# Five gathers of down weights ahead of GpSimd's first multiplication, and the token stream loaded behind them

### What is the reference?

```python
def _int4_block_qdq(w):                      # blocks of BLK = 16 along a row
    wb = w.reshape(out, C // BLK, BLK)
    s = jnp.maximum(jnp.max(jnp.abs(wb), axis=-1, keepdims=True) / 7.0, 1e-08)
    q = jnp.round(jnp.clip(wb / s, -8.0, 7.0)) * s
...
def _quant_w(w, reorder_index, select_num):  # w[:, reorder_index], then _int4_block_qdq
...
x = x + tanh(g_xattn) * xattn(layernorm(x), ctx, ctx, Wq, bq, Wk, bk, Wv, bv, gamma)
h = layernorm(x)                             # x, h: (32, 64, 512)
A, g = _quant_act(h, ri_in, 128)
gate, up = A @ _quant_w(w_gate).T * g, A @ _quant_w(w_up).T * g     # w_gate, w_up: (1376, 512)
Am, gm = _quant_act(silu(gate) * up, ri_mid, 128)
x = x + tanh(g_ffn) * (Am @ _quant_w(w_down).T * gm)                # w_down: (512, 1376)
```

### What was edited?

GpSimd issues the down gathers 0 to 4 (not 0 to 2) ahead of its first multiplication, and gathers 5 to 10 behind multiplications 0 to 5 (not 3 to 10 behind 0 to 7). Of the attention constants, pieces 0 and 1 (not 0 to 2) are set ahead of the first gather, pieces 2 to 10 behind multiplications 6 to 14 (before: 3 to 9 behind 8 to 14, and 10 behind the gate/up regathers). The sync engine waits for all down gathers, not for the gate/up gathers, before it loads the stream; the stores of gate/up items still follow the stream in its order.

```diff
+        DOWN_LEAD = 5
...
-            sp.wait_ge(gu_gathered[1], NT * 16)
+            sp.wait_ge(down_gathered, IT * 16)
             for t in range(TILES):
                 sp.dma_start(X[:, t * N:(t + 1) * N], x[t * P:(t + 1) * P, :]).then_inc(x_loaded, 16)
             for it in range(IT):
...
-            for k in range(3):
+            for k in range(2):
                 attention_constants(k)
             pool.wait_ge(small_loaded, 48)
             gather_gu(0)
             gather_gu(1)
-            for it in range(3):
+            for it in range(DOWN_LEAD):
                 gather_down(it)
             for k, (w, r, b0, nb) in enumerate(w_items):
                 pool.wait_ge(w_scaled, k + 1)
                 nc.gpsimd.tensor_tensor(blk(w), blk(w), bc(wr[0:r, b0:b0 + nb], nb), ALU.mult).then_inc(w_divided, 1)
-                if k + 3 < IT:
-                    gather_down(k + 3)
-                elif k - 5 < 11:
+                if k + DOWN_LEAD < IT:
+                    gather_down(k + DOWN_LEAD)
+                elif k >= 6:
                     pool.wait_ge(w_divided, k + 1)
-                    attention_constants(k - 5)
+                    attention_constants(k - 4)
             pool.wait_ge(gu_stored, 16 * IT)
             for it in range(IT):
                 regather_gu(it)
-            attention_constants(10)
             pool.wait_ge(ln_scales, 1)
```

### What did one profiled run look like?

One profiled execution on the slowest core, in us unless ns is written; L12 is line 12 of the kernel. 1 busy time (PEld: TensorE's weight loads), 2 busy tenths in 40 slices (PEclk: granted clock), 3 DMA queues, 4 the chain that ended last, 5 costly groups with the idle time before them and its releaser, 6 DMA issues.

```text
span 753.7 us, 13391 instructions
## 1 busy us (share of the span) xinstructions
PE 621.8 (82%) x4492; PEld 357.5 (47%) x4492; DVE 615.0 (82%) x1105; ACT 370.4 (49%) x484; POOL 326.4 (43%) x340
## 2 busy tenths in 40 slices
PE   2543387898989898766999999999999369999996
PEld 2432263455555554553555555555545135554553
DVE  1989897699999998987888887888785778888882
ACT  1655488899999998763232213121321124343331
POOL 7877503455555554452311211121110157777751
PEclk9655599999999999998999999999999769999999
DMA  6972811222222222282300000000000001111122
GB/s 243 371 313 77 299 38 29 59 72 78 69 78 68 78 69 59 66 243 93 113 1 0 0 0 0 0 0 0 1 29 1 0 0 57 57 57 56 57 71 70
DMA packets 36344, 55.99 MB, mean 74 GB/s; under 512 B 6368, under 2 KB 20704, under 8 KB 36304
## 3 DMA queue, kind: packets, MB, share of 16 engines
q1 hardware_dynamic: 31648, 37.19, 15.7%
q0 software_dynamic: 4656, 18.29, 6.9%
HBM read 30.94 MB, written 18.22 MB: 65 GB/s over the span
## 4 chain that ended last, share of the span: by engine, by line
PE 38%; DVE 29%; issue 12%; ACT 8%; POOL 5%; DMA 5%; SPq 2%; DVEq 1%; POOLq 0%; ACTq 0%
PE PS L1012 20%; PE PS L1082 9%; DVE H L1519 4%; DVE mixed L1493 3%; POOL H L563 2%; ACT H L1211 2%; DVE XG L1835 2%; SPq L439 2%; DVE XG L1836 2%; PE PS L1069 1%; DMA H<-h_blk 1%; DVE w_gu L1442 1%; PE PS L822 1%; PE PS L797 1%; ACT PS L1342 1%
## 5 line engine op out<-in xcount | busy, mean ns | idle before, releaser
L1012 PE MATMUL PS<-w_gu,mixed 128*128 128x464 f16 (+1 forms) x1152 | 229.7, 359 | 4.7 <-DVE mixed L1720 2.6
L1012 PEld LDWEIGHTS PS<-w_gu,mixed 128*128 128x128 f16 x1152 | 112.1, 98 | 113.6 <-issue 8.0
L1082 PE MATMUL PS<-w_down,qa_all 128*128 128x512 f16 (+1 forms) x352 | 106.1, 383 | 3.6 <-DVE mixed L1875 2.5
L588 POOL TENSOR_TENSOR H<-H 128x1024 f16<-128x1024 f32 x32 | 75.7, 2365 | 61.3 <-ACT H L1217 57.4
L1493 DVE TENSOR_REDUCE mixed<-PS 128x2 f32<-128x1024 f32 x64 | 77.9, 1218 | 12.4 <-PE PS L822 7.5
L638 POOL TENSOR_TENSOR qa_all<-qa_all,a_blk 128x512 f32<-128x512 f32 x15 | 15.9, 1057 | 144.4 <-DVE qa_all L1641 144.4
L1297 ACT ACTIVATE mixed<-PS,sc 128x464 f32<-128x464 f32 (+1 forms) x48 | 30.6, 638 | 86.4 <-PE PS L1012 86.4
L1211 ACT ACTIVATE H<-PS 128x1024 f32<-128x1024 f32 x64 | 65.7, 1027 | 14.4 <-PE PS L847 13.6
L1217 ACT CAST H<-H 128x1024 f16<-128x1024 f32 x64 | 67.1, 1048 | 1.5
L1082 PE MATMUL PS<-w_down,mixed 128*128 128x512 f16 (+1 forms) x176 | 67.4, 383 | 0.0
L866 PEld LDWEIGHTS PS<-mixed,H 128*128 128x128 f16 x1536 | 53.1, 98 | 27.6 <-issue 23.5
(11 more groups left out here) (215 smaller groups left out, 1180.3 us busy)
## 6 DMA issues: line engine op xcount, KB each, us to landing
H<-h_blk SPq DMA_DIRECT2D x192, 32.0 KB, 1.9
wt_scratch<-H SPq DMA_DIRECT2D x10, 512.0 KB, 9.2
H<-in_x SPq DMA_DIRECT2D x16, 256.0 KB
qa_all<-in_ctx_in SPq DMA_DIRECT2D x16, 256.0 KB, 2.7
x_scratch<-H SPq DMA_DIRECT2D x16, 256.0 KB, 2.0
xt_scratch<-H SPq DMA_DIRECT2D x16, 256.0 KB, 3.6
xg<-x_scratch SPq DMA_DIRECT2D x16, 256.0 KB, 2.7
out_y<-xg SPq DMA_DIRECT2D x16, 256.0 KB, 2.0
```

Of the source, the lines that this page charges most:

```text
L588: nc.gpsimd.tensor_tensor(p_lo[slot], p32[half], p_hi[slot], ALU.subtract).then_inc(p_lower_ready[half], 1)
L1012: last = nc.tensor.matmul(PS[:, 2 * w + slot, 0:w_n], a[u][:, jt * P:(jt + 1) * P], b[:, cc:cc + w_n], start=(k == 0), stop=(k == 3 * NT - 1))
L1082: last = nc.tensor.matmul(PS[:, 6 + u, :], a[u][0:r, it * P:(it + 1) * P], b[0:r, it * N:(it + 1) * N], start=(it == 0 and k == 0), stop=( ...
```

### What were the times without the change?

| | |
|---|---|
| median of 3 runs | 750.38 us (749.84 to 753.34) |
| profiled execution | 755.53 us, its span 753.7 us |
| busy in the span | PE 621.8 us, DVE 615.0 us, ACT 370.4 us, POOL 326.4 us |
| mean granted TensorE clock | 0.926 |
| DMA | 55.99 MB in the span |
| last down-weight gather issued by GpSimd | 43.83 us |
| first tile's attention projection starts | 90.07 us |

### What did the forecast say?

VectorE was taken to set the pace in the first 90 us: minus 4.0 us for its waits, minus 0.5 for the first gather, 0.2 back for the late multiplication, minus 4.3 in all: 746.1 us, range 743.9 to 749.2.

### Faster or slower?

Change in run time: -0.47%.

The changed kernel takes 747.89 us (median of 19 runs), the kernel before 751.16 us beside it: ratio 0.9953, 95% interval 0.9938 to 0.9967, or 2.5 to 4.7 us less. The profiled execution has a span of 748.7 us against 753.7. That difference of 5.0 us is not the gain itself: by the first attention projection the changed kernel is 3.74 us ahead.

What follows compares the result with a forecast made beforehand.

Steps and rivals of the forecast that it cites:

- The likeliest case given: Whole kernel: faster by more than half a per cent, chance 0.58.
- the case of within half a per cent: Whole kernel: time within half a per cent of the kernel before, chance 0.35.
- minus 4.0 us from VectorE's three waits: Weight quantisation, first 90 us: VectorE's waits of 3.53, 0.28 and 0.18 us for down weights all go, minus 4.0 us.
- the first gather 0.5 us earlier: GpSimd's start: the memset said to release its first gather moves behind it, another 0.5 us off.
- VectorE's slack: First multiplication about 0.5 us late on GpSimd; VectorE's slack mostly swallows it, leaving about 0.2 us off the gain.
- moving the stream costs nothing: Behind 43 us: stream and stores need 23 us at 419 GB/s, until 66 us, ahead of regathers near 69 us.
- The forecast's way to a slower kernel: At 280 GB/s stores end near 78 us, regathers start 5 us later, TensorE waits: about 753 us; slower, chance 0.07.

### Why was the prediction right, and where its steps missed?

**The main cause.** The changed kernel is 0.47% faster (ratio 0.9953, 0.9938 to 0.9967) because GpSimd issues its last gather of down weights at 38.06 us instead of 43.83. VectorE, whose work leads to the first attention projection, then never stands still for down weights: its waits of 3.53, 0.28 and 0.18 us are gone. With five gathers ahead of the first multiplication and nothing else changed, the kernel took 746.94 us, ratio 0.9941 (0.9922 to 0.9960), and reached the first attention projection at 86.32 us; the whole change reached it at 86.33 us, the kernel before at 90.07.

**The forecast.** 746.1 us with a range of 743.9 to 749.2 was forecast against 750.38, a drop of 4.3 us; 747.89 against 751.16 was measured, a drop of 3.3 us by the medians and 3.5 by the ratio. The time lies inside the range. The likeliest case given (0.58) was faster by over half a per cent; the measured 0.47% lies just outside it, in the case of within half a per cent (0.35), and its interval reaches into both.

**Right: minus 4.0 us from VectorE's three waits.** The largest term of the forecast was that VectorE's three waits for down weights would all go. They did, 3.99 us together. The transposes were expected to wait for ScalarE's last gate/up copy, near 45 us: they started at 45.85 us, released by it, with 3.86 us of idle time ahead of them. The lead is large enough that this copy is the limit, not the gather.

**Wrong: the first gather 0.5 us earlier.** The forecast took off 0.5 us because a memset, named in the profile as what released GpSimd's first gather after 0.56 us of idle time, was moved away. The gather starts at 4.29 us instead of 4.45, and even those 0.16 us are not the memset's: the gather waits for three small loads, as does ScalarE's first instruction, and starts 0.90 us behind the latter in both kernels (3.55 and 4.45 us before, 3.39 and 4.29 in the changed kernel). With both memsets still ahead of it the gather started at 4.29 us in one run and at 4.46 in another. The term was worth nothing.

**Wrong: who sets the pace, and VectorE's slack (0.2 us off the gain).** The forecast had VectorE set the pace and take up most of a late first multiplication in slack. The multiplication came 0.46 us later and VectorE's scale step of item 2 (the first item is item 0) as well, 25.16 us against 24.70: all of it was passed on. With six gathers ahead, a first multiplication 1.16 us later put the first projection 1.32 us later. From the first multiplication to the last down gather it is GpSimd's queue that sets the pace: a multiplication and a gather take some 3.10 us, with no wait for another engine, and VectorE's scale step ends 0.05 to 0.07 us behind each multiplication (25.56 and 25.49 us, for example). VectorE's own work on an item takes 3.02 us, the pace it kept for items with nothing of GpSimd's between the multiplications. VectorE's timeline had no brackets there, but that is not slack: it was held inside its own instructions. Its scale step of item 1 ran from 20.60 to 22.45 us while GpSimd's multiplication ran from 20.47 to 22.40. The work takes 0.31 us. The kernel before had the sign already: there the same step took 0.95 us, from 21.04 to 21.99 us, beside a multiplication that ended at 21.94.

**Missed: the moved memsets.** Constants are now set behind multiplications 6 and 7 as well, where there had been gathers, and the forecast gave this no cost. Each memset ran beside a scale step of VectorE, for example 47.06 to 47.58 us on GpSimd and 47.05 to 47.64 us on VectorE. The scale steps of items 8, 9 and 10 took 0.59 us each, before 0.40, 0.37 and 0.59, and the items came every 3.29 us instead of 3.10; by item 10 VectorE was 0.83 us later than before, 0.37 of it by the memsets. Constant 9, now ahead of the last multiplication, held the last scale step for 0.96 us instead of 0.38, and the lead at the end of the items fell from 3.55 to 3.05 us. With all these memsets behind the last multiplication, that end came at 65.65 us instead of 67.07, and the projection at 85.40 instead of 86.33.

**Missed in the other direction: constant 10.** The forecast gave nothing for this piece either. Before, its memsets at 87.62 to 88.67 us held one of VectorE's last layer-norm steps for 0.86 us; with the constant moved ahead of the regathers the step took 0.17. That gave back 0.69 us.

**The sum.** For the forecast's minus 4.3 us the traces give this: minus 3.99 for the waits, plus 0.46 for the late multiplication, plus 0.37 and 0.50 for the memsets, minus 0.69 for constant 10 is minus 3.35; measured at the first projection is minus 3.74. The last 0.4 us lies in pieces of some 0.1 to 0.2 us at the down items (reductions of 1.53 us instead of 1.59, scale steps of 0.31 instead of 0.41); no run separates them. That forecast and measurement lie so near each other is in part luck: 0.87 us of memset cost and some 1.1 us of gains (constant 10 and these pieces) were both left out. Behind the projection TensorE waits for the same things in both traces, though not equally long (10.6 us against 12.7 for the loads of `h_blk`, the largest difference). The spans of the changed kernel's runs alone reach from 743.5 to 748.7 us, and so nothing is read from the 5.0 us between the two profiled spans.

**Right in outcome only: moving the stream costs nothing.** The forecast used the moved stream to let the last down gather land early enough. That was not needed: with the five gathers ahead and the stream loaded as early as before the kernel took 747.12 us, ratio 0.9946 (0.9927 to 0.9964), and the transposes started at 45.82 us. What came true is that stream and stores, now together behind the down gathers, end before the regathers of gate/up weights want the stores. The times were off on both sides, though. The stores were to end 23 us behind the gathers, at 66 us, and ended 29 us behind the stream's release at 41.08, near 70.1 us; the regathers were to start near 69 us, some 5 us earlier than before, and started at 71.17, 3.06 us earlier. The margin is about 1 us, and without the lead it is gone: with the stream moved alone the down weights came 3.1 us earlier, as the last gather landed in 2.96 us and not 6.34, yet the kernel took 752.85 us, ratio 1.0027 (1.0007 to 1.0047). The regathers waited 5.90 us for the stores, constant 10 was queued behind them, and ScalarE's first normalisation waited for it until 91.20 us. With that one constant moved ahead of the regathers the same kernel took 747.54 us, ratio 0.9951 (0.9933 to 0.9970). The forecast's way to a slower kernel was that late stores delay the regathers and TensorE waits for these. Without the lead the stores were late, but TensorE, from 90 to 130 us, had no wait for a regather even where they started at 76.50 us; what waited was ScalarE, for the constant.

**How GpSimd holds VectorE.** The scale step, a tensor_scalar, ends 0.05 us behind GpSimd's multiplication (22.45 and 22.40 us) and 0.06 behind its memset (47.64 and 47.58), while the reductions of line 1408 keep their 1.16 us beside multiplications. The Trainium skill, "SBUF — State Buffer", section "Who interferes with whom", states that a `tensor_scalar` can, where its operands allow it, run in a mode that uses two ports and then shares a port pair with GpSimd, that whichever engine issues first holds the pair for its whole instruction while the other "fully blocks", and that on this chip `tensor_reduce` never contends. The trace agrees with the hold to the end of GpSimd's instruction and with the untouched reductions. Which engine issued first cannot be read from it: at the memset VectorE's row starts 0.01 us ahead of GpSimd's, and yet VectorE's instruction is the long one.

### What carries over to other kernels?

An engine without idle brackets may still be waiting inside its instructions. Compare the durations of one instruction over its repeats (here 0.31, 0.59, 1.85 us for the same line) and look at what the other engine ran until just then; a late start of that engine is then passed on in full. Work slipped into another engine's queue is priced by what it holds up and what stands behind it: a constant queued behind gathers that wait for stores cost 6 us at the first projection in one order and nothing in another. An idle row names one releaser; compare it with another engine that waits for the same thing before a gain is booked for taking it away. When a change has two halves with one aim, either may be enough: here an earlier issue (ratio 0.9941) and a free DMA path with one constant moved (0.9951) each gave all of it, and both together no more; with the earlier issue in place the down weights already waited for another engine's copy.

### What did the runs show of the hardware that was not expected?

- VectorE's tensor_scalar on 128 x 64 f32 takes 0.31 us alone and up to 1.85 us beside a GpSimd tensor_tensor (1.93 us), ending some 0.05 us behind it. It is held by a memset of 3 partitions (0.52 us) in the same way: 0.59 us. Beside the issue of an indirect gather by GpSimd (0.95 us) it took 0.32 us in the changed kernel, 0.31 and 0.34 with six gathers ahead and 0.43 with the stream put back: the issue does not hold it to its end.
- The last indirect gather (96 rows of 2 KB) landed 6.34 us behind its issue beside the sync engine's transfers, with the DMA engines at 419 GB/s, and 2.96 us behind it without them.
